# The second attention reordered, its last batch finished by groups of heads, and values of the first attention projected in other steps

## The edit

In the second attention:

- the product with the values moves from the second unit of a step to the first, and the query projections from the first to the second;
- the ring of stacks has eight slots in place of six, and terms are sent and stacked one step earlier;
- the inverse of the denominators is halved over two steps;
- the last batch is normalised group by group before its output projection, and the fill pieces of batch 2 stand in steps 15 to 18.

In the first attention the values of batches 0 and 1 are projected in steps two and three of their batch, and the split of the inverse comes after the third maxima. In both, the maxima's transposes come before the scores with keys as rows, and ScalarE keeps the maxima before the first exponential.

```diff
-SLOTS = 6
+STACK_SLOTS = (6, 8)
-PV_AT = ((1, 3), (1,))
+PV_AT = ({1: (0, 1), 3: (2, 3)}, {0: (0, 1)})
...
+                if inside and old < 0:
+                    rows.update({(1, 1): (True, [("v", b, 0, 0)]), (1, 2): (True, [("v", b, 0, 1)]),
+                                 (1, 3): (True, [("v", b, 1, 0)]), (2, 0): (True, [("v", b, 1, 1)]),
+                                 (2, 3): (False, []), (3, 0): (False, []), (3, 2): (False, []), (3, 3): (False, [])})
                 return rows[g, i][1] if rows[g, i][0] else []
             if i == 0:
-                return [("q", b + 1, g)] if more and g < 2 else []
-            rows = {0: [(old >= 0, ("sum", old)), (more, ("k", b + 1, 0, 0))],
-                    1: [(old >= 0, ("den", old, 0)), (old >= 0, ("den", old, 1)), (more, ("k", b + 1, 1, 0))],
+                return []
+            tail = {15: [("sum", 2)], 16: [("den", 2, 0), ("den", 2, 1)], 17: [("o", 2, 0, 0), ("o", 2, 0, 1)],
+                    18: [("o", 2, 1, 0), ("o", 2, 1, 1)]}
+            last = [("dg", k - ATT_STEPS)] if 0 <= k - ATT_STEPS < GROUPS else []
+            if k >= ATT_STEPS:
+                return tail.get(k, []) + last
+            rows = {0: [(old >= 0, ("sum", old)), (more, ("q", b + 1, 0)), (more, ("k", b + 1, 0, 0))],
+                    1: [(old >= 0, ("den", old, 0)), (old >= 0, ("den", old, 1)), (more, ("q", b + 1, 1)),
+                        (more, ("k", b + 1, 1, 0))],
...
-                    if n < STACK_UNITS:
+                    if at == 0 and n < STACK_UNITS:
...
+                    if at == 1:
+                        if k == 0:
+                            send_terms(at, 2)
+                        if k == 1:
+                            stack_terms(at, 2)
+                        if k % UNIT_STEPS == 1 and n + 1 < STACK_UNITS:
+                            send_terms(at, n + 1)
+                        if k % UNIT_STEPS == 0 and 2 < n < STACK_UNITS:
                             stack_terms(at, n)
...
+                    def spread_group(g1):
+
+                        pe.wait_ge(s.o_kept, G0 + GROUPS * (BATCH - 1) + g1 + 1)
+                        bank = use("dg", g1)
+                        mm(PS[:, bank, 0:SEQ], K("den_pick"), O[:, (BATCH - 1) % 2, g1], start=True, stop=True)\
+                            .then_inc(s.ring_ready, 1)
+
+                    def output_group(g1):
+
+                        if g1 == 0:
+                            pe.wait_ge(s.max_ready, unit(1, ATT_STEPS, 0))
+                        pe.wait_ge(s.last_on, g1 + 1)
+                        for c in range(CH):
+                            last = mm(PS[:, 2 + c, 0:SEQ], A("o", g1, DIM, c * P, P), O[:, (BATCH - 1) % 2, g1],
+                                      start=g1 == 0, stop=g1 == GROUPS - 1)
+                            if g1 == GROUPS - 1:
+                                last.then_inc(s.last_out, 1)
...
                     for i in range(KT):
                         query_score(i)
+                        due = pieces(at, k, i)
+                        if due and due[0][0] == "m":
+                            maxima_to_rows(due.pop(0)[1])
                         key_score(k - 3, i)
-                        if i in PV_AT[at]:
-                            probs_times_v(k - 4, i - 1)
-                            probs_times_v(k - 4, i)
-                        for name, *which in pieces(at, k, i):
+                        for kt in PV_AT[at].get(i, ()):
+                            probs_times_v(k - 4, kt)
+                        for name, *which in due:
                             piece[name](*which)
+                        if at == 1 and i == KT - 1 and ATT_STEPS < k < ATT_STEPS + GROUPS:
+                            output_group(k - ATT_STEPS - 1)
+                        if at == 1 and i == KT - 1 and k == ATT_STEPS + GROUPS - 1:
+                            output_group(GROUPS - 1)
...
+                def normalise_group(g1):
+
+                    o = O[:, (BATCH - 1) % 2, g1]
+                    bank, free = ready("dg", g1)
+                    if g1 == 0:
+                        dve.wait_ge(s.rlow_ready, BATCH * at + BATCH - 1)
+                    else:
+                        dve.wait_ge(s.last_on, g1)
+                    v.reciprocal(rden[:, :], PS[:, bank, 0:SEQ]).then_inc(free, 1)
+                    wait_read(dve, at, "dg", g1)
+                    v.tensor_tensor(o, o, rden[:, :], ALU.mult).then_inc(s.last_on, 1)
...
-                    if at == 1 and not last_step:
+                    if at == 1:
                         maximum(0)
+                        if g == 1 and has(at, k - 1, "sum"):
+                            invert(old, (1,))
+                            split_inverse(old)
                         maximum(1)
-                        if has(at, k, "sum"):
-                            invert(old, (0, 1))
+                        for c in range(CH):
+                            if has(at, k, "o", old, c):
+                                keep_output(old, c)
+                        if g == 0 and has(at, k, "sum"):
+                            invert(old, (0,))
```

More of the change, by code:

```diff
@@ L54 @@
 YSQ_STEP, YMS_STEP, YROOT_STEP, YRS_STEP, M1_STEP = 14, 15, 16, 17, 18
-SLOTS = 6
+STACK_SLOTS = (6, 8)
 UNIT_STEPS = 2
 STACK_UNITS = CH * BATCH
-RING_UNITS = SLOTS // UNIT_STEPS
 TERMS = 3
 TERM_ROWS = TERMS * HD
-PV_AT = ((1, 3), (1,))
+PV_AT = ({1: (0, 1), 3: (2, 3)}, {0: (0, 1)})
 RING = (5, 6, 7)
@@ L86 @@
 CSIZES = dict(mean=P, eps=1, y_eps=1, token_pick=BLOCKS * P, head_mean=P, head_sum=P, reduce=2 * 32, ident=P,
-              head_pick=CH * P, any_pick=P, blocks=BLOCKS, head_var=CH * 32, sums=32)
+              head_pick=CH * P, any_pick=P, blocks=BLOCKS, head_var=CH * 32, sums=32, den_pick=P)
 RSIZES = dict(spread=S * P, sum_pick=GROUPS * P)
@@ L176, in build @@
             split = sb("split", [P, CH, 2, HT + SEQ], F32R, stack=st)
-            stacks = sb("stacks", [P, SLOTS * PAIRS * (HT + SEQ)], F32R, stack=st)
+            stacks = sb("stacks", [P, STACK_SLOTS[0] * PAIRS * (HT + SEQ)], F32R, stack=st)
             O = sb("O", [P, 2, GROUPS, SEQ], stack=st)
@@ L232, in build @@
             ring_ready bank5_free bank6_free bank7_free qhi_ready qlo_ready khi_ready klo_ready rhigh_ready rlow_ready
-            ld_fixed fixed_rows sent0 sent1 stacked0 stacked1
+            last_on last_out last_kept ld_fixed fixed_rows sent0 sent1 stacked0 stacked1
             scores_ready max_ready mhi_ready mlo_ready shift0 shift1
@@ L243, in build @@
                   for at in range(2)]
-        fixed = [nc.dram_tensor(f"fixed{at}", (3, SLOTS * PAIRS * ((HT, SEQ)[at] + SEQ)), F32, kind="Internal").ap()
+        fixed = [nc.dram_tensor(f"fixed{at}", (3, STACK_SLOTS[at] * PAIRS * ((HT, SEQ)[at] + SEQ)), F32, kind="Internal").ap()
                  for at in range(2)]
@@ L322, in fill @@
             more, late = inside and b + 1 < BATCH, inside and b not in early_v(at)
-            if k == STEPS - 1:
+            if at == 0 and k == STEPS - 1:
                 return {0: [("den", old, 0)], 1: [("den", old, 1)]}.get(i, [])
@@ L333, in fill @@
                         (3, 2): (late, [("v", b, 1, 0)]), (3, 3): (late, [("v", b, 1, 1)])}
+                if inside and old < 0:
+                    rows.update({(1, 1): (True, [("v", b, 0, 0)]), (1, 2): (True, [("v", b, 0, 1)]),
+                                 (1, 3): (True, [("v", b, 1, 0)]), (2, 0): (True, [("v", b, 1, 1)]),
+                                 (2, 3): (False, []), (3, 0): (False, []), (3, 2): (False, []), (3, 3): (False, [])})
                 return rows[g, i][1] if rows[g, i][0] else []
             if i == 0:
-                return [("q", b + 1, g)] if more and g < 2 else []
-            rows = {0: [(old >= 0, ("sum", old)), (more, ("k", b + 1, 0, 0))],
-                    1: [(old >= 0, ("den", old, 0)), (old >= 0, ("den", old, 1)), (more, ("k", b + 1, 1, 0))],
+                return []
[7 more added lines that the diff above has]
+                        (more, ("k", b + 1, 1, 0))],
                     2: [(old >= 0, ("o", old, 0, 0)), (old >= 0, ("o", old, 0, 1))],
                     3: [(old >= 0, ("o", old, 1, 0)), (old >= 0, ("o", old, 1, 1))]}
-            return [piece for due, piece in rows[g] if due]
+            return [piece for due, piece in rows[g] if due] + tail.get(k, [])
         def pieces(at, k, i):
@@ L369, in build @@
                             ends += [piece[:3]]
-                after = {STEPS - 2: [("sum", BATCH - 1)], STEPS - 1: [("o", BATCH - 1, 0), ("o", BATCH - 1, 1)]}.get(k, [])
+                after = []
                 if at == 0:
+                    after += {STEPS - 2: [("sum", BATCH - 1)], STEPS - 1: [("o", BATCH - 1, 0), ("o", BATCH - 1, 1)]}.get(k, [])
                     after += {YMS_STEP: [("yms", 0)], YRS_STEP: [("yrs", 0)],
@@ L386, in stack_rows @@
         def stack_rows(at):
+            SLOTS = STACK_SLOTS[at]
```

(124 more changed lines are left out.)

## The program it belongs to

```python
# layer 1: keys and values from 256 context rows and 256 own rows, 16 heads of 16
h = jnp.concatenate([x, latents], axis=1)
q = (latents @ q_w + q_b).reshape(b, k_len, NH, DH)
kv = (h @ kv_w + kv_b).reshape(b, p + k_len, NH, DH, 2)
attn = softmax(where(mask, einsum('bkhd,bnhd->bhkn', q, kmat) / DH, -inf))
attn_out = einsum('bhkn,bnhd->bkhd', attn, v) @ out_w + out_b + residual   # then rmsnorm and MLP
# layer 3: keys and values from 256 context rows only
attn = softmax(where(mask, einsum('bhtd,bhsd->bhts', Q, K) * scale, -inf))
return hidden_states + tanh(gate) * (einsum('bhts,bhsd->bhtd', attn, V) @ Wo.T)
```

## Baseline

| what | value |
|---|---|
| time, median of 3 runs | 754.08 us (753.17 to 754.45) |
| the profiled execution's own time | 752.92 us |
| span of the profiled execution | 750.8 us |
| PE (TensorE) busy | 629.2 us, 84% |
| DVE (VectorE) busy | 460.6 us, 61% |
| ACT (ScalarE) busy | 292.3 us, 39% |
| POOL (GpSimd) busy | 214.4 us, 29% |
| maxima, DVE L1342, of 96 units in both attentions | 117.3 us, 1222 ns each |
| exponentials, ACT L1628, 96 units | 98.3 us, 1024 ns each |

### Profiler output for the unedited kernel

The page is one execution under the profiler, slowest core; times in us unless marked ns, Lnnn a source line. Parts: engine busy times, 40 slices in busy tenths (PEclk is TensorE's granted clock), DMA queues, the critical chain, the costliest instruction groups (busy, mean ns, idle before and its releaser), DMA issues.

```text
span 750.8 us, 9372 instructions
## 1 busy us (share of the span) xinstructions
PE 629.2 (84%) x3688; PEld 390.0 (52%) x3688; DVE 460.6 (61%) x585; ACT 292.3 (39%) x427; POOL 214.4 (29%) x247
## 2 busy tenths in 40 slices
PE   5798897688769899888798997988976989778776
PEld 2344445456535556454566773444454667445444
DVE  3527869966555676767234448088799656546653
ACT  2322141132515766547436433412312343466450
POOL 1142844330112222211124326038453210222000
PEclk9899998989788999999889999999988899889999
DMA  9500000000765655530000031000000013556600
GB/s 333 242 1 0 1 0 1 1 0 5 190 136 132 184 129 129 128 65 3 1 1 1 0 121 62 0 1 0 1 1 0 1 39 92 131 138 164 142 17 29
DMA packets 15970, 49.23 MB, mean 66 GB/s; under 512 B 2556, under 2 KB 7294, under 8 KB 13344
## 3 DMA queue, kind: packets, MB, share of 16 engines
q1 hardware_dynamic: 15928, 48.65, 24.0%
HBM read 31.47 MB, written 16.96 MB: 65 GB/s over the span
## 4 chain that ended last, share of the span: by engine, by line
PE 59%; DVE 32%; issue 3%; ACT 3%; DMA 2%; SPq 0%; POOL 0%; DVEq 0%; ACTq 0%
DVE mx L1342 6%; PE PS L713 6%; PE PS L916 5%; PE PS L568 5%; PE PS L569 5%; PE PS L930 4%; DVE PS L1152 4%; PE PS L872 3%; PE PS L834 3%; PE PS L630 3%; PE PS L897 3%; PE PS L824 2%; DVE xaP L1167 2%; DVE xm L1122 2%; DVE sx L1167 2%
## 5 line engine op out<-in xcount | busy, mean ns | idle before, releaser
L1342 DVE TENSOR_REDUCE mx<-PS 128x2 f32<-128x1024 f32 (+1 forms) x96 | 117.3, 1222 | 68.3 <-PE PS L872 42.1
L1628 ACT ACTIVATE probs<-PS 128x1024 f32<-128x1024 f32 x96 | 98.3, 1024 | 85.5 <-PE PS L897 85.1
L916 PE MATMUL PS<-probs,vp 128*32 128x256 f32 x768 | 54.9, 407 | 0.0
L687 PE MATMUL PS<-vhi,sel 128*128 128x512 f32 x64 | 37.8, 590 | 17.9 <-DVE xc L1167 5.2
L1763 POOL TENSOR_TENSOR xm<-xm,xaP 128x1024 f32<-128x1024 f32 x20 | 44.2, 2227 | 26.5 <-DVE xm L1122 26.5
L1833 POOL CAST mxs<-mx 128x8 fp32r<-128x8 f32 x32 | 6.2, 193 | 158.2 <-DVE mx L1342 158.2
L1152 DVE TENSOR_TENSOR PS<-PS,kS 128x512 f32<-128x512 f32 x64 | 43.5, 686 | 8.8 <-PE PS L690 8.7
L897 PE MATMUL PS<-stacks 51*128 51x256 f32 x384 | 42.1, 299 | 7.0 <-ACT probs L1628 6.5
L872 PE MATMUL PS<-stacks 49*128 49x512 f32 x128 | 33.5, 519 | 16.1 <-DVE mx L1342 15.6
L1771 POOL TENSOR_TENSOR sq<-sq,rr 128x512 f32<-128x512 f32 x16 | 20.4, 1276 | 79.9 <-DVE sq L1167 79.9
L897 PEld LDWEIGHTS PS<-stacks 51*128 51x128 f32 x384 | 35.5, 199 | 13.7 <-ACT probs L1628 9.4
(11 more groups left out here) (199 smaller groups left out, 1357.5 us busy)
## 6 DMA issues: line engine op xcount, KB each, us to landing
stacks<-planes SPq DMA_DIRECT2D x16, 576.0 KB
planes<-split SPq DMA_DIRECT2D x8, 768.0 KB, 3.8
stacks<-planes SPq DMA_DIRECT2D x16, 384.0 KB
planes<-split SPq DMA_DIRECT2D x8, 512.0 KB, 2.9
wa<-in_wa SPq DMA_DIRECT2D x1, 3328.0 KB, 21.7
wr<-in_w SPq DMA_DIRECT2D x3, 1024.0 KB, 6.3
planes<-split SPq DMA_DIRECT2D x24, 128.0 KB, 2.8
planes<-split SPq DMA_DIRECT2D x8, 256.0 KB, 3.9
```

The lines of the kernel that those rows point to most:

```text
L687: mm(PS[:, bank, :], R("spread", j), vhi[:, n], start=True, stop=False)
L916: last = mm(PS[32 * h:32 * h + 32, 4, (G % 2) * SEQ:(G % 2 + 1) * SEQ], vp[:, place, block + kt, head * VW:head * VW + 32], probs[:, G % 2 ...
L1342: v.tensor_reduce(out, got, AX_X, ALU.max).then_inc(s.max_ready, 1)
L1628: a(probs[:, G % 2, kk, t].rearrange("p e i q -> p e (i q)"), PS[:, 0:2, :], ACT.Exp)\
```

## Forecast, written ahead of the run

The prediction took TensorE as the engine to watch in the second attention. Its terms, 7 + 3 + 7.5 + 2 = 19.5 us saved, gave 734.5 us, expected between 728 and 742.

## Timing with the edit

Run time went up by 0.78%.

The changed kernel takes 759.16 us (median of 7 runs, 755.65 to 760.84), the kernel before 753.17 us beside it (751.54 to 755.01). The ratio is 1.0078, with a 95% interval of 1.0055 to 1.0101: slower by 6 us. The profiled execution of after has a span of 758.9 us and a mean granted clock of 0.924, that of before 750.8 us and 0.932.

The account below looks back on a forecast made before the run.

Parts of the forecast that it names:

- the one on the first attention: First attention: TensorE gains nothing from the moved values; the split of the inverse and one moved values copy give 2 us.
- The product in the first unit: Second attention: moving the values product shortens a step from 5.5 to 4.7 us, 9 us over twelve or so steady steps.
- The inverse in two halves: Second attention: the inverse stands between two maxima and the spreading waits for it, a loss of 2 us, leaving 7.
- The sends and the slots: Second attention: earlier sends and eight slots give back perhaps 3 of TensorE's 4.0 us DMA wait.
- strongest way to the other side: Second attention: late maxima rows delay key scores about 1.5 us over 16 steps, reciprocals delay last maxima; 757 us; slower 0.04.
- The tail: End of kernel: normalising by groups leaves about 4 of 9.6 us, and batch 2's output no longer precedes it; 7.5 us less.

## Afterwards

### Why the prediction was wrong

The forecast was 734.5 us, 19.5 us faster; measured were 759.16 us, 6 us slower. A step begins here with its first maxima on VectorE; each attention has 16.

**The main cause is the new place of the maxima's transposes in the first attention.** Once a step, two matmuls turn the maxima of an earlier step into rows. They were set between the scores with queries as rows and those with keys as rows. With only this put back (beside ScalarE's copy of the maxima, which put back alone changed nothing: 759.04 us) the kernel takes 752.04 us, so it costs 7.0 us, more than the whole measured loss. Part of it is seen step by step: queries' scores, keys' scores, transposes and fill piece take 1.85 us in the old order, and 2.24 us with the transposes in front of the keys' scores, because these take 0.43 us behind the transposes instead of 0.24 and the fill piece 1.06 instead of 0.86. Steps 9 to 11 of the first attention take 9.5 to 9.8 us each for 9.2 to 9.4. From the start of step 5 to that of step 16 this is 3.4 us (101.1 and 97.7 us, in two kernels that differ in the place of the transposes alone). The other large part stands in steps 3 and 4, which took 22.6 us with the transposes in front and 20.4 us in the old order; the granted clock stood at half (0.50) up to 250 us in one and up to 244 us in the other. The two profiled executions are 5.7 us apart in all. The price is not fixed: with the values where they were before, the new order costs 14.6 us (764.11 against 749.53 us), and in the profiled executions 6.1 us stand in the second attention, whose code is the same and whose granted clock from step 1 to 16 was 0.81 in one and 0.86 in the other. Why the clock fell further there is open.

The scores use 49 or 51 rows in the upper or the lower 64 of TensorE, the transposes and projections all 128, so in the new order TensorE goes from scores to a piece of all rows twice where it did so once in the old one. The Trainium skill, TensorE: Matmul & The Clock Gate, in the part on packing small matmuls, says that a weight load overlaps matmuls in flight only when its row group differs. The sequences of 1.85 and 2.24 us agree with that; no run here isolates it.

**The step that failed most** is the one on the first attention: that TensorE gains nothing there, while the split of the inverse and the copy of values give 2 us. It counted the moved fill pieces and left the transposes out altogether, though the diff moves them in both attentions: their term was put at nothing and measured 7.0 us. The moved values did not give what was forecast either. They speed up steps 1 and 2 (15.2 us for 17.9), and then the clock stands at half later, in steps with more work. With the old order of the maxima, putting the values back too took the time from 752.04 to 749.53 us; with the new order, putting them back alone gave 764.11 us. What the values are worth by themselves is open. The split of the inverse did move out of the way: step 12, where it stood, took 10.89 us before, 10.01 in the changed kernel and 8.50 with order and values as before. The half clock of that step (from 318 to 322 us before, from 323 to 327 us in the changed kernel) is absent in the last of these, so it is part of the difference.

**The product in the first unit: mechanism right, its reach too long.** A steady step of the second attention was forecast at 4.7 us and takes 4.77 for 5.49. But it was counted over "twelve or so" steps, and only steps 10 to 13 gain: 4.4 us, not 9. Of these, steps 10 and 11 give 1.4 us. The rest is steps 12 and 13, where before the change the inverse stood ahead of step 13's first maxima and the clock stood at half from 707 to 711 us.

**The inverse in two halves: mis-sized, its mechanism missed.** The forecast took off 2 us for the spreading of the denominators, which waits for the inverse. The loss came another way. The transposes and the fill pieces take their banks in turn from a ring of three PSUM banks. In step 9 the transposes need the bank that the sum of the denominators holds until the second half of the inverse has read it, and TensorE stands still for 2.3 us in front of work that it has. With the half clock that follows, step 9 takes 9.65 us for 5.56. With the transposes behind the product again, the wait is 1.1 us and the step takes 6.69 us. A second place, the whole inverse of batch 2 between the maxima of steps 15 and 16, makes step 15 last 7.33 us for 5.49.

**The sends and the slots: no gain.** TensorE waited 4.0 us for stacked queries and keys, and 3 us of that were to come back. They turned into 3.5 us of waits for the row of maxima, which stands behind a send's landing and the stacks in the queue. With the sends as before the stack waits are 4.0 us again and the time 757.07 us, not told apart from 759.16. The prediction had named late rows of maxima as its strongest way to the other side, at 757 us. They took back this gain, but they are not what made the kernel slower: that its 757 us lies near the measured time is luck.

**The tail: right, a little too large.** 9.6 us from the reciprocal to the last addition became 3.9; from step 16 to the end 5.7 us are gained, against 7.5 forecast.

With the first attention's order and values both as before, the kernel takes 749.53 us, ratio 0.9957 (0.9932 to 0.9982). So even the part that works is worth 3 us, not 17.5, and most of that is step 12 of the first attention: the second attention takes 108.3 us from its first maxima to the end, for 109.1 before. Some 10 us gained there in steps 10 to 14 and in the tail are nearly used up by the stalls and the half clock of steps 1 to 9, by step 9 itself and by step 15.

### What to carry to other kernels

Price every piece that a diff moves, also the 0.3 us ones: the transposes, set between scores that use half of TensorE's rows, made the piece behind them 0.19 us and the next one 0.20 us longer, and once in each step that came to 3.4 us over eleven steps, before what the clock added. When a piece that takes its bank from a shared ring is set ahead of independent work, ask who holds that bank and when it lets go: here TensorE kept the program's order and stood 2.3 us with that work behind it. A gain per steady step is to be multiplied by the steps that are steady in the trace, not by the length of the loop. And read a stage's granted clock beside its length before the stage is blamed.

### What the runs showed of the hardware that was not expected

- Scores with keys as rows, four matmuls on 51 rows each, took 0.24 us in the chain behind others of their kind and 0.43 us behind transposes over 128 rows, at a granted clock of 1.00.
- The half clock also stood while TensorE was busy: in the changed kernel it was busy 9.67 of 10 us from 240 to 250 at 0.50. With the old order of the maxima, the moved values, which fill steps 1 and 2 more densely, shifted the half clock from 219 to 230 us to 227 to 244; with the new order, from 218 to 239 us to 227 to 251.
- The same code of the second attention took 85.1 to 91.2 us from step 1 to step 16 in five profiled kernels that differ only in the first attention, at mean granted clocks of 0.86 and 0.81 in the two extremes. So a part that is undone in another stage can be judged wrongly by the total alone.
- The table load of ScalarE took 1.28 us and the exponential followed 0.02 us behind its end. The Trainium skill, ScalarE: Activation LUTs, in What ACT_TABLE_LOAD costs, gives about 1283 ns for the load, which agrees, and some 1380 ns of drain besides. In these rows nothing of that length lies between the copy ahead of the load, the load and the exponential, and for this kernel the rows decide.
